# The odd batch's early part: 27 units beside the even batch's closing chain, where it was 19 units beside its attention

## The chip, the cores and the metric

The kernel runs on one core of a Trainium2 chip. The metric is the device time of one execution in microseconds, the median of several runs. TensorE does the matrix products and the transposes, VectorE (DVE) and ScalarE (ACT) the elementwise work and reductions, GpSimd (POOL) a few sums, and SyncE (SP) issues the DMAs. Each engine works through its own list of instructions in order, and they meet at semaphores.

## The reference, cut to what matters

Four batches of 512 tokens by 128 channels pass four layers in float32. Each layer is followed by a residual add and a layer norm:

```python
x = _layernorm(x + _L0_attn_ref(x, ...))   # 16 heads of 8 channels, softmax over 512 keys
x = _layernorm(x + _L0_ffn_ref(x, ...))    # 8 heads, 8 gated experts, causal softmax
x = _layernorm(x + _L1_attn_ref(x, ...))   # gated linear attention, one head
x = _layernorm(x + _L1_ffn_ref(x, ...))    # mixture of 8 experts, top 2
```

The change touches the first layer alone: `q = rmsnorm(x Wq + bq)`, `k` likewise, `attn = softmax(q k^T * scale)`, `out = (attn v) Wo + bo`.

## The kernel before, in words

**Stages and pairs.** The stages are called l0, ffn, gla and moe, for the four layers. Batches go in pairs, an even and an odd one. `two_by_two` says what stands beside what: ahead of a loop of two passes, l0 of batch 0 runs alone; in the loop follow l0_odd beside ffn of the even batch, gla of the even beside ffn of the odd, gla of the odd beside moe of the even, and, in the first pass only, l0 of batch 2 beside moe of batch 1. The last moe runs alone behind the loop. Two stages with the same scratch tiles never run together.

**Units.** Every stage is written, for each engine, as a generator that stops at each `yield`; what lies between two yields is a unit. `unit_order` merges the units of the two stages into one written order, equal for all engines, by `UNIT_TIMES` and the factors in `PACE`. Nothing is reordered on the chip: an engine that waits in one unit holds up everything behind it, of both stages.

**l0.** An even batch's l0 has 16 units of prelude (projections and splits of both batches of its pair) and then l0 units 0 to 113. The 16 heads form four groups of four. For each head and each tile of 128 queries there is a score matmul, 128 by 512 (L702, recorded as L639, the helper `mm`), and VectorE's maximum over the keys (`m_tok`, L1373). After the 16 tiles of a group TensorE transposes the maxima (L708), VectorE splits them into three bfloat16 parts (`m_row`, L1379 to L1385), and SP stores them to DRAM (L424) and loads them as three more rows of the stack of queries (L428), from which the scores are computed a second time, transposed and with the maximum taken off (75 rows, not 72). ScalarE exponentiates those (`probs_a`, L1055), TensorE multiplies them with the values (eight matmuls, 128 by 16), ScalarE copies the group's sums (`tiles_a`, L1059), TensorE transposes them (L644), VectorE normalizes (L1397, L1399). A group has SLOTS = 19 units: 16 tiles and 3 between groups. The second pass over a group begins LEAD = 27 units behind the first, so units 27 to 102 carry it, and from unit 76 on an even batch has only this second pass left. Units 103 to 106 end it.

**The closing chain**, units 107 to 113 of each batch: TensorE transposes the heads' outputs into bank A0, ScalarE copies them (L1066), TensorE applies `wo0`, VectorE adds the residual (L1411) and takes statistics (L1294, L1298), ScalarE computes the reciprocal deviation (L1015, L1017), VectorE scales (L1305), TensorE transposes the result, ScalarE copies it to `x_chan` (L1074) and raises `l0_done`. The ffn stage and l0_odd wait for it.

**The early part of the odd batch**, called the lead: `with_lead` runs, behind each unit of the even batch's l0 from index LEAD_FROM on, one unit of `l0(..., lead=True)` of the odd batch, EARLY of them. They are units 0 to EARLY-1 of the odd batch; l0_odd begins with unit EARLY. So far EARLY is 19, group 0's scores, their transpose and the store of their rows; the load into the stack (unit 21) is issued in l0_odd.

**Banks.** PSUM has eight banks. `s_bank` gives the bank of score n and how many maxima have to be done before it: with `first` (before the loop) three banks in turn, for batch 3 one bank, A0, so that each of its scores waits for the reduction of the one before. The moe stage uses banks 3 to 6 (B3 to B6).

**SP's order.** SP waits in order, too. At the end of moe's last matmuls it issues the load of 4 MB of expert weights for the next pass; in the last unit of moe's tail it stores that batch's output and waits for the store.

## Time and profile before

| | us |
|---|---|
| median of 3 runs (1223.08, 1230.67, 1224.84) | 1224.84 |
| the profiled execution | 1225.48 |
| its span, first to last instruction | 1223.70 |
| TensorE busy | 1091.9 |
| VectorE busy | 750.1 |
| ScalarE busy | 514.1 |
| first even l0 ends (x_chan copied) | 120.33 |
| second even l0 ends | 710.84 |

Times in the rows below are counted from the first instruction of the profiled execution. A duration of a matmul is from its start to the end of its drain, so two that follow one another overlap in the rows; how long one keeps TensorE is the distance to the next start.

### The profile page before, as it was taken

The page shows a single profiled execution, that of the slowest core. Times are in us where ns is not written, and L with a number is a line of the kernel's source. Part 1 is how long each engine was busy: PE and PEld are TensorE (multiplying, and loading weights), DVE is VectorE, ACT ScalarE, POOL GpSimd, SP SyncE. Part 2 cuts the span into 40 slices and gives each one's busy share as a digit, 9 for nine tenths or more (in the row PEclk, how much of TensorE's full clock was granted, in tenths as well). Part 3 has the DMA queues.
Part 4 walks back from the last instruction along what each step waited for, and adds up shares of the span by engine and source line. Part 5 has one row for each costly group of instructions (what it writes and reads, how often), then busy time and mean ns, then how long its engine had stood idle before and what let it go on. Part 6 is the DMA issues. An engine that isn't in the chain of part 4 may idle for free.

```text
span 1223.7 us, 17077 instructions
## 1 busy us (share of the span) xinstructions
PE 1091.9 (89%) x4696; PEld 541.5 (44%) x4696; DVE 750.1 (61%) x1759; ACT 514.1 (42%) x1069; POOL 30.8 (3%) x31
## 2 busy tenths in 40 slices
PE   3886999998989989997889769999989999899896
PEld 2122434443446644653333234445444675456443
DVE  4775776535667756847655548664448686486512
ACT  3254346553333315235356532655451432242343
POOL 2000000000100000000000001000001000000000
PEclk8589999999989998999999979999998999899898
DMA  3614000000010001003300320000001000100000
GB/s 95 192 47 180 1 2 2 2 1 1 1 70 1 1 20 51 2 17 90 111 21 22 117 80 2 2 1 2 1 1 69 2 2 1 69 1 1 12 1 9
DMA packets 20163, 39.73 MB, mean 32 GB/s; under 512 B 3623, under 2 KB 15655, under 8 KB 19031
## 3 DMA queue, kind: packets, MB, share of 16 engines
q1 hardware_dynamic: 20060, 38.51, 9.7%
q8 instruction: 47, 0.77, 0.3%
q14 instruction: 56, 0.45, 0.1%
HBM read 30.91 MB, written 7.59 MB: 31 GB/s over the span
## 4 chain that ended last, share of the span: by engine, by line
PE 79%; DVE 11%; issue 4%; ACT 3%; DMA 2%; SPq 0%; DVEq 0%; ACTq 0%
PE bank L639 73%; DVE m_tok L1373 4%; PE bank L828 3%; PE bank L644 2%; DMA experts<-w_in 1%; ACT probs_a L1055 1%; DVE tiles_b L1713 1%; DVE tiles_b L1502 1%; DVE x_tok L1305 0%; DMA k_scr<-probs_a 0%; DVE ln_st_a L1294 0%; ACT tiles_b L1225 0%; DMA region<-k_scr 0%; DVE tiles_a L1305 0%; DVE tiles_a L1348 0%
## 5 line engine op out<-in xcount | busy, mean ns | idle before, releaser
L639 PE MATMUL bank<-region 128*128 128x128 f32 (+3 forms) x1120 | 251.6, 338 | 41.4 <-DVE m_tok L1373 16.2
L1373 DVE TENSOR_REDUCE m_tok<-bank 128x1 f32<-128x512 f32 x256 | 170.2, 686 | 109.1 <-PE bank L639 108.2
L1055 ACT ACTIVATE probs_a<-bank 128x512 f32<-128x512 f32 x256 | 148.1, 597 | 195.9 <-PE bank L639 195.3
L639 PEld LDWEIGHTS bank<-region 128*128 128x128 f32 (+2 forms) x1120 | 124.5, 150 | 199.2 <-DVE m_tok L1373 85.8
L1218 ACT ACTIVATE probs_b<-bank,b1c 128x512 f32<-128x512 f32 x128 | 87.8, 687 | 163.9 <-PE bank L639 163.7
L1502 DVE TENSOR_TENSOR tiles_b<-bank,tiles_b 128x512 f32<-128x512 f32 x128 | 88.2, 689 | 96.3 <-PE bank L639 96.3
L639 PE MATMUL bank<-tiles_b,experts 128*128 128x512 f32 x256 | 136.0, 613 | 2.0 <-DVE tiles_b L1502 1.9
L639 PE MATMUL bank<-x_chan,experts 128*128 128x512 f32 x256 | 136.7, 617 | 0.0
L639 PE MATMUL bank<-probs_b,experts 128*128 128x512 f32 x256 | 134.2, 606 | 1.7 <-ACT tiles_b L1225 1.6
L639 PE MATMUL bank<-experts,x_chan 128*128 128x512 f32 x256 | 115.6, 594 | 0.2
L1128 ACT ACTIVATE p_ring<-p_ring,f_negmax 128x128 f32<-128x128 f32 (+3 forms) x128 | 71.5, 558 | 88.5 <-DVE f_negmax L1475 87.5
L639 PE MATMUL bank<-f_k,f_q 128*128 128x128 f32 (+3 forms) x256 | 97.7, 465 | 7.5 <-DVE f_negmax L1475 5.6
L1456 DVE COPY_PREDICATED vals<-oh,bank 128x512 f32<-128x512 uint32 x112 | 79.9, 724 | 39.1 <-ACT vals L1105 23.4
L1475 DVE CUSTOM_DVE_ANT_0 p_ring<-bank,cut_row 128x128 f32<-128x128 f32 (+3 forms) x128 | 62.5, 488 | 39.5 <-PE bank L639 37.1
L639 PE MATMUL bank<-gmT,pick_wide 128*128 128x512 f32 x128 | 81.0, 633 | 5.4 <-DVE tiles_b L1502 3.7
L639 PE MATMUL bank<-probs_a,vaug 128*16 128x512 f32 x512 | 69.4, 614 | 3.4 <-DVE tiles_a L1399 1.7
L639 PEld LDWEIGHTS bank<-experts,x_chan 128*128 128x128 f32 x256 | 47.7, 189 | 54.8 <-issue 33.3
L639 PEld LDWEIGHTS bank<-probs_b,experts 128*128 128x128 f32 x256 | 47.1, 194 | 55.4 <-issue 43.6
L1121 ACT ACTIVATE probs_b<-bank 128x128 f32<-128x128 f32 (+3 forms) x128 | 55.1, 430 | 38.3 <-PE bank L828 37.8
L1706 DVE TENSOR_TENSOR tiles_b<-bank,tiles_b 128x512 f32<-128x512 f32 x32 | 22.1, 689 | 72.5 <-PE bank L639 64.3
L639 PEld LDWEIGHTS bank<-x_chan,experts 128*128 128x128 f32 x256 | 48.6, 199 | 38.0 <-issue 33.4
L828 PE MATMUL bank<-ident,p_ring 128*128 128x128 f32 x320 | 59.4, 284 | 1.4 <-ACT probs_b L1121 1.1
(214 smaller groups left out, 1123.1 us busy)
## 6 DMA issues: line engine op xcount, KB each, us to landing
experts<-w_in SPq DMA_DIRECT2D x4, 2048.0 KB, 7.7
region<-q_scr SPq DMA_DIRECT2D x16, 288.0 KB
region<-k_scr SPq DMA_DIRECT2D x16, 288.0 KB
experts<-ve_in SPq DMA_DIRECT2D x2, 2048.0 KB, 7.6
experts<-oe_in SPq DMA_DIRECT2D x2, 2048.0 KB, 12.8
k_scr<-probs_a SPq DMA_DIRECT2D x6, 384.0 KB, 4.2
k_scr<-p_ring SPq DMA_DIRECT2D x6, 384.0 KB, 8.4
x_tok<-x_in SPq DMA_DIRECT2D x4, 256.0 KB, 3.3
```

Source lines behind the costliest of these rows:

```text
L639: return pe.matmul(o, lhsT=l, rhs=r, start=start, stop=stop, skip_group_check=True)
L644: last = pe.transpose(dst[:, t * P:(t + 1) * P], src(t), w["ident"][:])
L828: last = pe.transpose(bank[B5][:, kt * P:(kt + 1) * P], p_ring[:, g % P_RING, kt * P:(kt + 1) * P], w["ident"][:])
L1055: act.activation(probs_a[:, j % RING_A, :], bank[st_bank(batch, first, j)[0]][:], ACT.Exp).then_inc(s["st_exp"], 1)
L1121: act.activation(probs_b[:, g % RING, 0:n], bank[B5][:, 0:n], ACT.Copy).then_inc(s["f_back"], 1)
L1128: act.activation(p, p, ACT.Exp, scale=-1.0, bias=f_negmax[:, t, h:h + 1], accum_out=f_den[:, t, h:h + 1]).then_inc(s["f_exp"], 1)
L1218: act.activation(probs_b[:, i % RING, :], bank[B3 + i % 2][:], ACT.Relu, bias=w["b1c"][:, i:i + 1]).then_inc(s["relu"], 1)
L1373: dve.tensor_reduce(m_tok[:, n:n + 1], bank[s_bank(batch, first, u, n)[0]][:], AX.X, ALU.max).then_inc(s["s_max"], 1)
L1456: dve.copy_predicated(v, oh[:, heads, e].bitcast(U32).unsqueeze(2).to_broadcast([P, HF, FD]), bank[ve_bank(i)][:].rearrange("p (h k) -> p ...
L1475: dve.tensor_tensor_reduce(p_ring[:, g % P_RING, 0:n], bank[B3][:, 0:n], w["cut_row"][:, S - n:S], -1.0, 3.4e38, ALU.add, ALU.min, f_negma ...
L1502: dve.tensor_tensor(tiles_b[:, c % 2, :], bank[B4][:], tiles_b[:, 3 + duo % 2, :], ALU.mult).then_inc(s["g_in"], 1)
L1706: dve.tensor_tensor(tiles_b[:, 2 + e % 3, :], bank[B5][:], tiles_b[:, e % 2, :], ALU.mult).then_inc(s["moe_mul"], 1)
```

## The change

The odd batch's early part has 27 units. It begins with unit 87 of the even batch's l0 and ends with its last, 113, so that units 20 to 26 of it stand beside the closing chain. Eight scores of group 1 move from l0_odd into it, l0_odd begins with unit 27, and the load of group 0's rows into the stack moves into the early part. In the first of these scores TensorE also waits for all of the even batch's exponentials. For batch 3, scores 16 to 23 go to bank B7, still one at a time. The constants' load before the loop keeps its place in the even batch alone. The four tables in `PACE`, which decide how the units of two stages are merged, have other factors.

```diff
-EARLY = SLOTS
+EARLY = LEAD
-LEAD_FROM = 2 * PRELUDE + 4 + GROUPS * SLOTS
+LEAD_FROM = 2 * PRELUDE + 4 + L0_UNITS + 2 + LN_UNITS - EARLY
 PACE = {
-    ("l0_odd", "ffn"): (1.0330, [(8, 1.371), (20, 1.000), (20, 0.609), (20, 0.809), (20, 0.683), (2, 1.163), (5, 1.201)],
+    ("l0_odd", "ffn"): (1.0538, [(20, 1.074), (20, 0.609), (20, 0.598), (20, 0.683), (2, 1.163), (5, 1.201)],
...
-    ("l0", "moe"): (1.0027, [(6, 1.010), (6, 0.659), (4, 1.004), (27, 0.760), (13, 1.357), (13, 1.182), (14, 1.000), (13, 1.033), (13, 1.142), (14, 1.000), (2, 0.641), (5, 0.846)],
-        [(3, 0.894), (8, 0.542), (11, 1.000), (11, 0.438), (11, 1.097), (11, 0.709), (12, 1.001), (3, 1.000), (5, 0.984)]),
+    ("l0", "moe"): (1.0646, [(6, 0.971), (6, 0.188), (4, 1.004), (27, 1.011), (13, 1.357), (13, 1.177), (14, 1.000), (13, 1.033), (13, 1.142), (14, 1.414), (2, 0.641), (5, 0.846)],
+        [(3, 0.549), (8, 0.197), (11, 1.000), (11, 0.438), (11, 1.097), (11, 0.403), (12, 1.001), (3, 0.997), (5, 0.511)]),
...
-                        if first and g == 0:
+                        if first and g == 0 and not lead:
                             load_tokens(at, par, b)
...
             if first:
                 return B3 + n % 3, n - 2
-            if batch[1] == 3:
-                return A0, n
+            if batch[1] == 3 and n < LEAD - 3:
+                return (A0 if n < GROUP * T else B7), n
...
                             pe.wait_ge(s["m_rows"], at("m_rows", g))
+                        if i == 0 and g and lead:
+                            pe.wait_ge(s["st_exp"], counter((batch[0], batch[1] - 1))("st_exp", H0 * T))
                         mm(bank[to][:], stack[0:PROD_ROWS, 0, h, t * P:(t + 1) * P],
```

## Rows read from the trace of the kernel before

**Rows 1.** The page, part 1: TensorE's busy time, share and instructions.
```profile
PE 1091.9 (89%) x4696; PEld 541.5 (44%) x4696; DVE 750.1 (61%) x1759; ACT 514.1 (42%) x1069; POOL 30.8 (3%) x31
```

**Rows 2.** Stretches: length, each engine's busy time, granted clock, DMA share, GB/s.
```profile
109.70:120.80 11.10, 3.64 (x24) 2.52 (x20) 3.61 (x15) 2.29 (x5) 1.26 (x1) 0.88 0.26 74
120.80:163.00 42.20, 42.19 (x118) 19.20 (x119) 32.09 (x49) 14.44 (x25) 2.08 (x2) 0.95 0.00 1
163.00:205.00 42.00, 38.73 (x222) 17.62 (x221) 26.17 (x69) 26.35 (x67) 2.04 (x2) 1.00 0.01 3
670.70:692.10 21.40, 17.75 (x78) 6.21 (x74) 12.62 (x20) 11.06 (x21) 0.00 (x0) 1.00 0.09 29
692.10:701.30 9.20, 6.90 (x39) 1.98 (x39) 4.59 (x12) 5.13 (x10) 0.00 (x0) 1.00 0.63 222
701.30:716.60 15.30, 3.59 (x20) 2.52 (x21) 5.01 (x23) 2.20 (x6) 1.17 (x1) 0.74 0.61 220
```

**Rows 3.** In order of time, first closing: start, length, engine, line, operation, tiles.
```profile
91.95 1.05 PE L639 MATMUL bank<-probs_a,vaug 128*16 128x512 f32 x8
94.72 1.05 PE L639 MATMUL bank<-probs_a,vaug 128*16 128x512 f32 x8 [0.22 <-ACT probs_a L1055]
...
103.20 0.28 PE L708 MATMUL bank<-ident,m_tok 128*16 128x128 f32 x1 [0.89 <-DVE m_tok L1373]
104.39 0.28 DVE L1385 TENSOR_TENSOR m_row<-m_rest,m_row 16x128 bf16<-16x128 f32 x1
...
106.18 1.05 PE L639 MATMUL bank<-probs_a,vaug 128*16 128x512 f32 x8
108.72 1.05 PE L639 MATMUL bank<-probs_a,vaug 128*16 128x512 f32 x8 [0.96 <-ACT probs_a L1055]
...
114.68 0.69 DVE L1411 TENSOR_TENSOR x_tok<-bank,x_tok 128x512 f32<-128x512 f32 x1 [2.83 <-PE bank L639]
...
117.40 1.12 DVE L1305 TENSOR_SCALAR x_tok<-x_tok,ln_mv_a,ln_r_a 128x128 f32<-128x128 f32 x4 [0.60 <-ACT ln_r_a L1017]
118.58 1.12 PE L644 MATMUL bank<-ident,x_tok 128*128 128x128 f32 x4 [3.94 <-DVE x_tok L1305]
119.73 0.60 ACT L1074 ACTIVATE x_chan<-bank 128x512 f32<-128x512 f32 x1 [2.36 <-PE bank L644]
...
120.81 0.61 PE L639 MATMUL bank<-region 72*128 72x512 bf16 x1 [1.11 <-ACT x_chan L1074]
```

**Rows 4.** TensorE in order of time, first ffn stage: a score among value matmuls.
```profile
134.30 0.38 PE L639 MATMUL bank<-region 72*128 72x512 bf16 x1
134.52 2.74 PE L639 MATMUL bank<-experts,x_chan 128*128 128x512 f32 x6
```

**Rows 5.** VectorE in order of time, lead scores beside moe.
```profile
681.95 0.69 DVE L1373 TENSOR_REDUCE m_tok<-bank 128x1 f32<-128x512 f32 x1 [0.61 <-PE bank L639]
683.12 0.69 DVE L1373 TENSOR_REDUCE m_tok<-bank 128x1 f32<-128x512 f32 x1 [0.48 <-PE bank L639]
683.73 0.68 DVE L1706 TENSOR_TENSOR tiles_b<-bank,tiles_b 128x512 f32<-128x512 f32 x1
684.33 0.68 DVE L1713 TENSOR_TENSOR tiles_b<-tiles_b 128x512 f32<-128x512 f32 x1
684.93 0.69 DVE L1373 TENSOR_REDUCE m_tok<-bank 128x1 f32<-128x512 f32 x1
```

**Rows 6.** In order of time, second closing and the jump.
```profile
699.47 1.05 PE L639 MATMUL bank<-probs_a,vaug 128*16 128x512 f32 x8
...
702.30 0.29 DVE L1399 TENSOR_TENSOR tiles_a<-bank,m_rest 128x128 f32<-128x128 f32 x1
...
716.60 0.61 PE L639 MATMUL bank<-region 72*128 72x512 bf16 x1 [6.40 <-issue]
```

**Rows 7.** Stretches of 2 us, as in the second group: the clock.
```profile
118.00:120.00 2.00, 1.12 (x4) 0.72 (x4) 0.52 (x3) 0.27 (x1) 0.00 (x0) 0.56 0.00 0
124.00:126.00 2.00, 2.00 (x5) 0.81 (x5) 1.97 (x2) 1.11 (x2) 0.00 (x0) 0.74 0.00 0
```

More of the change, by code:

```diff
@@ L118 @@
 PACE = {
-    ("l0_odd", "ffn"): (1.0330, [(8, 1.371), (20, 1.000), (20, 0.609), (20, 0.809), (20, 0.683), (2, 1.163), (5, 1.201)],
-        [(1, 0.778), (9, 1.000), (16, 0.886), (16, 1.000), (2, 0.973), (24, 1.000), (22, 1.002), (44, 1.000), (2, 0.813), (5, 1.449)]),
-    ("gla", "ffn"): (1.0201, [(3, 1.376), (10, 1.585), (11, 0.903), (1, 0.583), (16, 0.434), (20, 0.900), (8, 0.787), (5, 1.022)],
-        [(1, 0.498), (9, 1.019), (16, 0.975), (16, 1.010), (2, 0.738), (24, 1.000), (22, 0.663), (22, 2.084), (22, 1.000), (2, 1.286), (5, 8.620)]),
-    ("gla", "moe"): (1.0378, [(3, 1.230), (10, 1.535), (11, 1.125), (1, 0.938), (16, 0.559), (20, 1.000), (8, 1.197), (5, 1.619)],
[3 rows of a table removed]
+    ("l0_odd", "ffn"): (1.0538, [(20, 1.074), (20, 0.609), (20, 0.598), (20, 0.683), (2, 1.163), (5, 1.201)],
+        [(1, 0.752), (9, 1.009), (16, 0.886), (16, 1.000), (2, 1.036), (24, 1.000), (22, 0.701), (22, 1.000), (22, 1.005), (2, 0.716), (5, 1.954)]),
+    ("gla", "ffn"): (1.0201, [(3, 1.376), (10, 1.584), (11, 0.923), (1, 0.599), (16, 0.428), (20, 0.921), (8, 0.767), (5, 1.046)],
+        [(1, 0.732), (9, 1.019), (16, 0.999), (16, 0.969), (2, 0.167), (24, 1.000), (22, 0.695), (22, 2.084), (22, 1.000), (2, 1.252), (5, 25.782)]),
+    ("gla", "moe"): (1.0383, [(3, 1.249), (10, 1.537), (11, 1.133), (1, 0.751), (16, 0.559), (20, 1.000), (8, 1.197), (5, 1.619)],
[3 rows of a table added]
 }
```

2 rows, old and new, of the table PACE are left out of this document.

## The prediction

> **What bounds the kernel now.** I read the page first, then busy times by stretch, then the instructions in order of time around the two places where the odd batch's early part runs. TensorE is busy 89% of the span [rows 1]. The stretches say where that holds: beside the first ffn stage it is full, 42.19 of 42.20 us, and nearly full in the 42 us behind it; in the even batch's closing chain it does 3.64 of 11.10 us, and in the second closing with the jump back to the loop's start 3.59 of 15.30 us [rows 2]. So a score matmul costs its whole time in the ffn stage and, as far as TensorE goes, nothing beside a closing chain. But that chain is a chain: TensorE, ScalarE and VectorE hand one tile to and fro, and every instruction of the odd batch that stands between two of its steps on VectorE lengthens it. The reader should see in [rows 3] that VectorE idles only briefly within the chain's second half: 2.72 us from the residual add to the scaling, of which 0.60 us is a wait for ScalarE.
>
> **What moves.** The early part ("lead") runs twice: before the loop, and at the end of the loop's first pass, beside the last moe stage. I count l0 units from 0 to 113; the last seven (107 to 113) are the closing. Before, lead units 0 to 18 stand beside units 76 to 94. After, 0 to 26 stand beside 87 to 113. Units 0 to 15 are the 16 scores of head group 0, unit 16 is the row-maximum work, 19 to 26 are eight scores of group 1 that l0_odd no longer has. No instruction is added or dropped. SP's store of the row maxima moves with unit 16, its load back into the stack moves ahead of the stage, to unit 108.
>
> **What the ffn stage gets back.** A score there pushes the next matmul by 0.22 us (134.30 to 134.52, [rows 4]); eight are 1.8 us, and the stage has no cover for them. The first stands in the half-clock stretch and costs 0.2 us more. Behind 163 us the stage idles 3.3 of 42 us [rows 2], some of it on the single score bank; seven fewer scores fall there by the new order of units (count of the order that the tables give), for which I take 0.4 us. Together 2.4 us, twice: **-4.8 us**. Ends: -2 (no idle is saved and ScalarE's exponentials, now beside the projections, cost some back) and -8 (all of the 3.3 us goes too, and a little more, in one stage and half in the other).
>
> **The first end (before the loop).** Here lead scores rotate over three banks. Four units with scores take 2.77 us (91.95 to 94.72), four without 2.54 us (106.18 to 108.72) [rows 3]: the pairing costs little wherever it stands. What moves is unit 16: its wait and its row work (103.20 to 104.67) leave the middle of the attention and now stand on VectorE before the last normalization, which they and the last two reductions hold up by about 1.3 us; against it some 1.8 us are saved upstream (that wait, and a group change without scores). Net -0.5, ends -2 and +1.5. In the closing, the score of lead unit 21 is issued behind the output projection and its reduction stands ahead of the residual add: about 0.4 us to land and 0.69 us to reduce, **+1.1**. The reductions of units 22 and 23 stand between the statistics and the scaling: 1.3 us where 0.60 us was idle, **+0.7**. Sum of this end **+1.3 us**, before l0_done, which the ffn stage waits for. The three reductions behind the scaling run beside the transpose and ScalarE's copy.
>
> **The second end (beside moe).** Here the lead scores share one bank (A0, then B7): a score can't start until the one before is reduced. The reductions begin 1.17 us apart when nothing stands between (681.95 to 683.12), and 1.81 us when an expert's weighing and adding do (683.12 to 684.93) [rows 5]; so VectorE has about 0.5 us to spare in each turn, and what exceeds that is paid. Before, the 16 scores took 21.4 us, and moe's matmuls filled TensorE to 17.75 us of it [rows 2].
> - Units 76 to 86 lose their scores: eleven sixteenths of 21.4 are 14.7 us. What is left for TensorE is eight scores of the even batch at 0.22, two value blocks at 1.0, a transpose at 0.6, and five moe units of two matmuls at about 0.43 each (six take 2.74, [rows 4]), with one row matmul 9.2 us; I take 9.5. **-5.2**.
> - Units 87 to 102 now carry 16 turns of 1.2 us, 19.2 us. Into them falls the end of moe by the new order: its last weighing and two additions (2.2 us), its residual add and statistics (1.9), its scaling (1.1); each less 0.5, 3.6 us. Together 22.8, against about 15.0 before (the last 6.7 us of the first stretch and 8.3 us behind 692.1). **+7.8**.
> - From the last score to the normalization: landing 0.4, reduction 0.7, transpose 0.4, row work 1.2, normalization 0.55, is 3.3 us; before 2.2 (about 700.4 to 702.59, [rows 6]). **+1.1**.
> - In the closing: +1.1 as above, and +1.3 where unit 23's score has to wait for unit 22's reduction, so that both and a landing stand before the scaling. Behind the transpose TensorE has two more scores, the second waiting for the reduction of the first, before it can jump: **+1.2**. The jump itself (6.40 us without work before 716.60, [rows 6]) stays.
> Sum of this end **+7.3 us**. Ends: +2, if ScalarE and TensorE had been the slower part in 692 to 701 anyway, and +13, below.
>
> SP: the store of the even batch's output, with its wait, now stands ahead of the row store, and two refills ahead of the load back. The parts take a few us in all (1.4 us for a store of rows, 2.3 us for the output by the page), and the load is wanted only at the stage's start, over 10 us later. Cost nothing; if the cover went (the 4 MB expert load in front of it), TensorE would wait at the stage's first score. The small shifts in the other stages' tables leave the counts by eight units equal within one: 0, ends -2 and +2.
>
> **Sum.** +1.3 +7.3 -4.8 = **+3.8 us**. The profiled execution took 1225.48 us (span 1223.70 and 1.78 around it), 0.64 above the median of the three runs shown, 1224.84. In its own frame 1229.3; against the median 1228.6, so **1229 us**.
>
> **Rivals.**
> *The clock holds.* In the first closing TensorE's clock falls from 2.4 to 1.2 GHz at about 118 us, while TensorE idles 3.94 us before the last transpose, and is back only in 124 to 126 us [rows 7]; about 4 us of matmuls run at half rate, 2 us lost. Three scores now fall into that idle time. If they hold the clock the sum is +1.8, 1227 us. Against: they come in its first microsecond or so, and what is left is again some 4 us. The Trainium skill (TensorE: Matmul & The Clock Gate, "Why this matters for your kernels") says to leave no long idle gap between bursts of matmuls, or the clock falls back; by that rule a better filled closing could keep it, and the sum would be 2 us lower. In the second closing the jump empties TensorE in any case. 12%.
> *The gap was free and the ffn stage opens.* If the reductions slip into waits that my count took for work, the first end costs 0, the second +2, and each ffn stage gives 5.5 (1.8 and the 3.3 of idle, and 0.4): -9, 1216 us. For it: VectorE is busy 12.62 of 21.4 us in the second lead stretch [rows 2]. Against: the turn of one bank counts there, not the share. 10%.
> *Slower: the one bank decides.* If in units 87 to 102 nearly every turn has something of moe or of the even batch between its reductions, a turn costs 1.8 us instead of 1.2: 16 times 0.6 is 9 to 10 us more, +13.5, 1238 us. It decides once VectorE has over 0.5 us of other work in most turns. For: TensorE executes in order, so a late score also holds back the even batch's next one. Against: by the order only three or four turns have moe's work. 10%.
> *The load back comes late.* The rows' load behind the expert load, some 3 us in one stage: 1232 us. 6%.
> The forecast itself, with its terms off by their usual amount: 62%.
>
> **Range and chances.** 1219 to 1237 holds the forecast with its bounds, the clock and the late load, and leaves out most of the two outer rivals. 1% is 12.2 us, about what this kernel's measurement can tell from none. Faster by more (below 1212.6) needs the open-stage rival and more on top, 4%; slower by more (above 1237.1) is most of the one-bank rival, 8%; within 1% 88%.
>
> **What would show it.** In the changed profile: the stretch from the last value block (108.72 before) to ScalarE's x_chan copy about 2 us longer in the first end, with L1373 reductions between L1298 and L1305; the same about 7 us later in the second; the first ffn stage's TensorE-full stretch shorter by about 2 us; the clock at half rate again as that stage begins. Wrong if: the second end comes out within 2 us of before (then turns were not what limited it), the clock stays up, or the ffn stages shrink by 4 us each.

## The result, and the profile after

The changed kernel takes **1241.63 us** (median of four runs, 1237.51 to 1246.44), the kernel before 1223.96 us (median of four, 1222.72 to 1230.67). The ratio is 1.0119, with a 95% interval of 1.0083 to 1.0156: slower, and outside the range of 1219 to 1237. The medians differ by 17.7 us; the ratio, in which the runs beside each other are compared, says 14.6. Differences below are of medians, where nothing else is said. The profiled execution of after is the slowest of its four (1246.44 us, span 1244.6); against the profiled execution of before it is 21.0 us longer, so the rows below show some 3 us more than the medians do.

The page of after, parts 1 and 2 (busy time, share and instructions; the granted clock in 40 slices, in tenths):

```profile
PE 1113.0 (89%) x4696; PEld 548.2 (44%) x4696; DVE 751.5 (60%) x1759; ACT 513.6 (41%) x1069; POOL 30.8 (2%) x31
...
PEclk8687899998989999998899959999999999899899
```

The instructions are as many as in [rows 1], and VectorE and ScalarE are as busy. TensorE is busy 21.1 us longer with the same 4696 matmuls: they ran slower, at a lower clock. Its idle time is as it was, 131.6 us where it was 131.8.

**Where the time went.** The copy into `x_chan` ends each layer. Its distances, in us (worked out from ScalarE's rows; "|" is "beside"):

| | before | after | difference |
|---|---|---|---|
| first l0 | 120.3 | 124.9 | +4.6 |
| l0_odd \| ffn, first pass | 173.7 | 174.6 | +0.9 |
| gla \| ffn, first pass | 152.6 | 150.7 | -1.9 |
| gla \| moe, first pass | 83.7 | 83.7 | 0 |
| **l0 \| moe** | **159.5** | **177.9** | **+18.4** |
| l0_odd \| ffn, second pass | 179.6 | 177.2 | -2.4 |
| gla \| ffn, second pass | 151.6 | 151.8 | +0.2 |

The rest (norms, gla beside moe, the last moe) adds up to +1.1. So one stage holds nearly all of it. Where in it? The row transposes mark the ends of its five groups of scores: four groups of the even batch, then group 0 of the odd one. From before, ScalarE's copies and TensorE's transposes in order of time:

```profile
550.69 0.60 ACT L1206 ACTIVATE x_chan<-bank 128x512 f32<-128x512 f32 x1 [0.34 <-PE bank L644]
...
599.25 0.28 PE L708 MATMUL bank<-ident,m_tok 128*16 128x128 f32 x1
...
668.21 0.28 PE L708 MATMUL bank<-ident,m_tok 128*16 128x128 f32 x1 [0.57 <-DVE m_tok L1373]
...
692.14 0.28 PE L708 MATMUL bank<-ident,m_tok 128*16 128x128 f32 x1 [0.57 <-DVE m_tok L1373]
...
710.24 0.60 ACT L1074 ACTIVATE x_chan<-bank 128x512 f32<-128x512 f32 x1 [2.36 <-PE bank L644]
```

And from after (L710 is the L708 of before, L1076 its L1074, L1375 its L1373, L1307 its L1305):

```profile
554.39 0.60 ACT L1208 ACTIVATE x_chan<-bank 128x512 f32<-128x512 f32 x1 [0.33 <-PE bank L644]
...
606.76 0.28 PE L710 MATMUL bank<-ident,m_tok 128*16 128x128 f32 x1
...
631.49 0.27 PE L710 MATMUL bank<-ident,m_tok 128*16 128x128 f32 x1
...
655.85 0.27 PE L710 MATMUL bank<-ident,m_tok 128*16 128x128 f32 x1
...
682.14 0.27 PE L710 MATMUL bank<-ident,m_tok 128*16 128x128 f32 x1
...
718.85 0.38 PE L710 MATMUL bank<-ident,m_tok 128*16 128x128 f32 x1 [1.37 <-DVE m_tok L1375]
...
732.26 0.60 ACT L1076 ACTIVATE x_chan<-bank 128x512 f32<-128x512 f32 x1 [3.63 <-PE bank L644]
```

From the first copy's end to the fourth transpose it is 116.9 us before and 127.2 after: **+10.2 us before the early part has begun**. Nothing of its new place stands in this stretch. Part of it is work moved forward: by the new order two units of moe more are done ahead of the fourth transpose, some 1.7 us (an estimate: four matmuls at 0.43 us, from [rows 4]). From there to the last copy's end it is 42.6 and 50.7: **+8.1 us**, where the forecast had +6.1 (its +7.3 without the 1.2 behind the copy).

The stretches of after at a lower clock (length, busy time of TensorE, its weight loads, VectorE, ScalarE and GpSimd, granted clock, DMA share, GB/s):

```profile
82.00:100.00 18.00, 16.43 (x56) 3.37 (x57) 4.65 (x12) 8.23 (x16) 0.00 (x0) 0.53 0.53 200
112.00:134.00 22.00, 15.81 (x46) 8.66 (x44) 14.70 (x36) 5.05 (x10) 1.26 (x1) 0.53 0.16 41
586.00:596.00 10.00, 5.52 (x10) 2.12 (x11) 2.92 (x6) 1.37 (x2) 0.00 (x0) 0.66 0.80 216
618.00:630.00 12.00, 10.89 (x26) 2.94 (x25) 4.10 (x7) 4.80 (x9) 0.00 (x0) 0.57 0.00 0
712.00:746.00 34.00, 21.52 (x61) 9.79 (x61) 21.16 (x54) 7.09 (x15) 1.26 (x1) 0.55 0.25 90
```

Half of full clock (0.50) is 1.2 GHz. At the same times the kernel before has 0.81, 0.84, 1.00, 1.00 and 0.85. Added up over the span by stretches of 2 us, the clock was at its lower level for 119 us before and for 182 us after.

**The two closings.** After, first closing, in order of time:

```profile
111.63 0.28 PE L710 MATMUL bank<-ident,m_tok 128*16 128x128 f32 x1 [1.17 <-DVE m_tok L1375]
...
113.30 0.29 DVE L1401 TENSOR_TENSOR tiles_a<-bank,m_rest 128x128 f32<-128x128 f32 x1
...
115.68 2.07 PE L639 MATMUL bank<-wo,tiles_a 128*128 128x128 f32 x8 [0.32 <-ACT tiles_a L1068]
...
118.22 0.69 DVE L1375 TENSOR_REDUCE m_tok<-bank 128x1 f32<-128x512 f32 x1 [2.13 <-PE bank L639]
118.83 0.68 DVE L1413 TENSOR_TENSOR x_tok<-bank,x_tok 128x512 f32<-128x512 f32 x1
...
120.86 1.25 DVE L1375 TENSOR_REDUCE m_tok<-bank 128x1 f32<-128x512 f32 x2
...
122.03 1.11 DVE L1307 TENSOR_SCALAR x_tok<-x_tok,ln_mv_a,ln_r_a 128x128 f32<-128x128 f32 x4
```

The reader should see the three places that the forecast named: the row work holds the normalization (111.63 to 113.30), a reduction stands ahead of the residual add (118.22), two stand ahead of the scaling (120.86). The output projection takes 2.07 us where it took 1.16: the clock was at half rate here from 113 us on, some five microseconds earlier than before the change (by stretches of 1 us: 0.50 in 113 to 114, where the kernel before has 1.00 up to 118).

After, second closing and what leads up to it:

```profile
699.86 0.69 DVE L1375 TENSOR_REDUCE m_tok<-bank 128x1 f32<-128x512 f32 x1 [0.48 <-PE bank L639]
...
701.04 0.69 DVE L1375 TENSOR_REDUCE m_tok<-bank 128x1 f32<-128x512 f32 x1 [0.49 <-PE bank L639]
...
708.59 1.48 DVE L1715 TENSOR_TENSOR tiles_b<-tiles_b 128x512 f32<-128x512 f32 x2
...
710.73 0.39 PE L639 MATMUL bank<-region 72*128 72x512 bf16 x1 [1.64 <-DVE m_tok L1375]
...
720.62 0.29 DVE L1401 TENSOR_TENSOR tiles_a<-bank,m_rest 128x128 f32<-128x128 f32 x1
...
737.59 1.03 PE L639 MATMUL bank<-region 72*128 72x512 bf16 x2 [3.55 <-issue]
```

The turns of the single bank are 1.18 us apart, with VectorE waiting 0.48 us in each, as in [rows 5]; when moe's additions come between (708.59), TensorE waits 1.64 us for a free bank. The jump empties TensorE for 3.55 us where [rows 6] has 6.40, since two scores still stood behind the transpose.

### The profile page after: what moved, and what is told of

Its sections match the earlier page's. It is cut to its first block, busy times and chain, and to the rows that moved or that the text cites. A ratio compares the mean times of both kernels' runs of the same rounds, so it can differ in the third digit from the quotient of the medians.

```text
span 1244.6 us, 17042 instructions
## 1 busy us (share of the span) xinstructions
PE 1113.0 (89%) x4696; PEld 548.2 (44%) x4696; DVE 751.5 (60%) x1759; ACT 513.6 (41%) x1069; POOL 30.8 (2%) x31
## 4 chain that ended last, share of the span: by engine, by line
PE 78%; DVE 10%; issue 4%; ACT 3%; DMA 3%; SPq 0%; DVEq 0%; ACTq 0%
PE bank L639 73%; DVE m_tok L1375 4%; PE bank L830 3%; PE bank L644 2%; DMA experts<-w_in 1%; DVE tiles_b L1504 1%; DMA k_scr<-probs_a 1%; ACT probs_a L1057 1%; DMA region<-k_scr 1%; DVE x_tok L1307 1%; ACT f_q L1095 0%; DVE tiles_b L1715 0%; DVE ln_st_a L1296 0%; ACT tiles_b L1227 0%; DVE tiles_a L1307 0%
## 5 line engine op out<-in xcount | busy, mean ns | idle before, releaser
L639 PE MATMUL bank<-region 128*128 128x128 f32 (+3 forms) x1120 | 259.5, 346 | 46.2 <-DVE m_tok L1375 25.6
L1375 DVE TENSOR_REDUCE m_tok<-bank 128x1 f32<-128x512 f32 x256 | 170.2, 686 | 115.6 <-PE bank L639 113.2
L639 PE MATMUL bank<-x_chan,experts 128*128 128x512 f32 x256 | 140.0, 631 | 5.1 <-DMA region<-k_scr 5.1
L639 PE MATMUL bank<-probs_b,experts 128*128 128x512 f32 x256 | 137.5, 620 | 2.6 <-ACT tiles_b L1227 2.5
L639 PE MATMUL bank<-probs_a,vaug 128*16 128x512 f32 x512 | 72.5, 640 | 2.6 <-ACT probs_a L1057 1.4
L1708 DVE TENSOR_TENSOR tiles_b<-bank,tiles_b 128x512 f32<-128x512 f32 x32 | 22.0, 689 | 73.1 <-PE bank L639 68.0
```

The costliest lines, as they stand in the source:

```text
L639: return pe.matmul(o, lhsT=l, rhs=r, start=start, stop=stop, skip_group_check=True)
L1375: dve.tensor_reduce(m_tok[:, n:n + 1], bank[s_bank(batch, first, u, n)[0]][:], AX.X, ALU.max).then_inc(s["s_max"], 1)
L1708: dve.tensor_tensor(tiles_b[:, 2 + e % 3, :], bank[B5][:], tiles_b[:, e % 2, :], ALU.mult).then_inc(s["moe_mul"], 1)
```

## The experiments

Ratios are to runs of the kernel before beside the same kernels; its median there was 1224.43, 1225.61, 1225.37 and 1225.36 us in the four groups of runs. "The table" is `PACE["l0", "moe"]`, the order of l0 beside moe.

### One half of the change at a time

**e1_table_only.** The kernel before with the new table and nothing else.

```diff
-    ("l0", "moe"): (1.0027, [(6, 1.010), (6, 0.659), (4, 1.004), (27, 0.760), ...
+    ("l0", "moe"): (1.0646, [(6, 0.971), (6, 0.188), (4, 1.004), (27, 1.011), ...
```

> The kernel before with one thing changed: the factors of the table for l0 beside moe are those of the changed kernel (early part as before, 19 units). Table theory: in the changed profile unit 73 of the second even batch's l0 comes 127.8 us after the x_chan copy that precedes that stage, against 117.5 us before, so the table costs about 10 us ahead of any part that the early part touches; this run should be near 1234 us, with the 10 us ahead of the third row transpose. Place theory (all of the loss is the early part's place beside the closing chain and the clock that falls with it): near 1224 us.

Measured: 1240.16 us (1236.65 to 1243.64), ratio 1.0122 [1.0081, 1.0163]. **The table alone costs 15.7 us**, with the early part where it was.

**e2_old_table.** The changed kernel with that table put back.

```diff
-    ("l0", "moe"): (1.0646, [(6, 0.971), (6, 0.188), (4, 1.004), (27, 1.011), ...
+    ("l0", "moe"): (1.0027, [(6, 1.010), (6, 0.659), (4, 1.004), (27, 0.760), ...
```

> The changed kernel with the old factors of the table for l0 beside moe, nothing else. Table theory: 1241.6 less about 10, near 1231 us, and what stays over the kernel before (about 7 us) lies in the two closings less what the ffn stages get back. Place theory: 1241 us.

Measured: 1234.79 us (1232.66 to 1235.65), 1.0081 [1.0055, 1.0106]: 6.8 us less than after. The head of the stage, up to the fourth row transpose, is as before again (118.4 us, was 116.9), but from there to the end it is 56.1 us, longer than after's 50.7. So the new table is bad in its head and right in its tail, for the new place.

**e3_ends_before.** The changed kernel, the 27 units beside units 80 to 106, so that none stands in the closing chain.

```diff
-LEAD_FROM = 2 * PRELUDE + 4 + L0_UNITS + 2 + LN_UNITS - EARLY
+LEAD_FROM = 2 * PRELUDE + 4 + L0_UNITS + 2 + LN_UNITS - EARLY - 7
```

> The changed kernel with the early part of 27 units begun 7 units earlier (even units 80 to 106, not 87 to 113), so that no score stands in a closing chain. Place theory, queue part: each closing loses the reductions between its steps, 2 to 4 us each, so 1234 to 1237 us; if the clock falls because TensorE has so little to do there, the closing's own idle time drops the clock again and only the queue part comes back. Table theory alone: 1241 us, as the table stays.

Measured: 1241.86 us (1241.41 to 1251.46), 1.0163 [1.0111, 1.0216]: no gain over after. Its profile has 184.4 us in l0 beside moe, against after's 177.9, and less in the stages around it.

**e4_both.** e2 and e3 together.

> The changed kernel with both: the old factors of the table for l0 beside moe, and the early part begun 7 units earlier. If the two causes add: about 1224 to 1227 us; the eight scores moved out of the full ffn stages (2 times 1.8 us) should then show as a gain over the kernel before, down to 1221 us, unless the clock or the single bank take it back.

Measured: 1229.53 us (1222.65 to 1236.86), 1.0042 [1.0016, 1.0068]. With the old table, keeping out of the closing chain is worth 5.3 us (1234.79 less 1229.53; 4.8 by the ratios); with the new one it was worth nothing. Table and place depend on each other.

### Which part of the table

**e7_splice.** The changed kernel; in l0 beside moe, the old order up to the 88th l0 unit (here and in the three kernels that follow, units of l0 are counted with the prelude), the new one behind it. The two units of moe that the new order has ahead at that place are put in there, so this head holds the same work as after's, in another order.

```diff
+    cut = lambda o: [i for i, t in enumerate(o) if t == "a"][SPLICE_AT - 1] + 1
+    head, tail = old[:cut(old)], new[cut(new):]
+    return head + ["b"] * missing + tail
```

> The changed kernel with the order of units of l0 beside moe spliced: up to the 88th l0 unit of the stage the order of the old table, behind it that of the new one, so that moe is still done early in the tail. Theory that the table's two halves act apart: the head as in the old table (fourth row transpose 117 to 118.5 us behind the x_chan copy, not 127), the tail as in the changed kernel (50.8 us from there to the end, not the 56.1 of the old table): the stage takes 168 to 170 us, and the run 1230 to 1232 us. If the tail is short only because the head had already done more of moe: tail near 56, 1235 us.

Measured: 1232.98 us (1231.63 to 1237.78), 1.0063 [1.0039, 1.0086]: **8.7 us less than after (6.9 by the ratios), by the head's order alone**. Its fourth transpose comes at 119.7 us of the stage, 7.4 us earlier than after's. Over the kernel before it stands by 7.4 us (7.7 by the ratio): that is the early part's new place with the order of the old head, which the forecast had at +3.8.

Three kernels then take the new order into the kernel before, one part each: of l0 units 0 to 15 (the prelude), of 16 to 87 (the groups of scores), and of 88 on.

```diff
+        due = max(done, now if NEW_FROM <= n < NEW_TO else was)
+        order += ["b"] * (due - done) + ["a"]
```

> The kernel before, with the new table's order of l0 beside moe for l0 units 0 to 15 of the stage alone (the prelude: projections and splits), the old order behind. New order there: two moe units more ahead of the splits (10 done, not 8, at the seventh l0 unit) and one more at the end of it. In the profile of the run with the whole new table the first row transpose comes 50.8 us behind the x_chan copy against 48.0. Theory that the prelude holds a share of the head's cost: 1227 to 1228 us. Theory that all comes from the scores' units: 1225 us.

Measured: 1231.15 us (1222.72 to 1234.3), 1.003 [1.0003, 1.0057], +5.8 at the median and +3.7 by the ratio, where 2 to 3 were expected.

> The kernel before, with the new order for l0 units 16 to 87 of the stage alone (the scores of all four groups), old order in the prelude and in the tail. In the run with the whole table the stretch from first to fourth row transpose takes 75.3 us against 68.9 before, some of it at half clock (612 to 622 us), of which filling matmuls brought back 2.4. Theory that the moe units come bunched there (24 to 34 in fourteen l0 units) and then leave the one-bank turns bare: most of the head's cost, 1230 to 1232 us. Theory that it is the prelude or the tail: 1225 to 1227 us.

Measured: 1227.07 us (1226.09 to 1235.25), 1.0013 [0.9991, 1.0034], +1.7 (+1.6 by the ratio): a miss. It was to be the main part.

> The kernel before, with the new order from l0 unit 88 of the stage on alone (moe's last ten units and its norm earlier), head as before. In the run with the whole new table the tail took 48.4 us against 42.6. Theory that the tail's order is right only for the later early part and costs about 6 us with the early part in its old place: 1230 to 1232 us. Theory that the tail was long only because the head put it off balance: 1225 us.

Measured: 1231.76 us (1229.82 to 1237.11), 1.0033 [1.0009, 1.0058], +6.4 (+4.0 by the ratio), as expected. The three add up to 13.9 us of the table's 15.7 by the medians, but to 9.3 of 14.9 by the ratios; in this group single runs of the kernel before lie between 1219.6 and 1234.0. Not even the medians' sum means that each part costs in the whole table what it costs alone, as their profiles show.

The head of the stage in pieces, in us (worked out from TensorE's rows, one profile each):

| | before | e7 | e13 | e14 | after |
|---|---|---|---|---|---|
| copy's end to the first transpose | 48.0 | 49.8 | 53.5 | 51.1 | 51.8 |
| to the second | 20.7 | 20.7 | 20.7 | 20.7 | **24.7** |
| to the third | 24.3 | 24.3 | 24.3 | 24.4 | 24.4 |
| to the fourth | 23.9 | 24.9 | 23.9 | 26.2 | 26.3 |

**The second piece is a matter of the clock.** Between these two transposes e14 and after have the same instructions in the same order (11 units of moe among 19 of l0). TensorE in order of time, first after, then e14, at the place where they part:

```profile
616.95 0.61 PE L639 MATMUL bank<-region 72*128 72x512 bf16 x2 [0.79 <-DVE m_tok L1375]
617.40 1.18 PE L639 MATMUL bank<-probs_b,experts 128*128 128x512 f32 x2
618.37 1.06 PE L639 MATMUL bank<-region 72*128 72x512 bf16 x2
...
616.79 0.61 PE L663 MATMUL bank<-region 72*128 72x512 bf16 x2 [0.79 <-DVE m_tok L1397]
617.23 1.02 PE L663 MATMUL bank<-probs_b,experts 128*128 128x512 f32 x2
618.10 0.60 PE L663 MATMUL bank<-region 72*128 72x512 bf16 x2
```

And the two pieces as stretches, after and e14, with the columns of [rows 2]:

```profile
606.76:631.49 24.73, 21.87 (x59) 7.39 (x59) 13.03 (x22) 9.48 (x15) 0.00 (x0) 0.79 0.00 1
606.60:627.28 20.68, 17.40 (x59) 6.37 (x59) 13.04 (x22) 9.26 (x15) 0.00 (x0) 1.00 0.00 1
```

In after the clock falls to half at 618 us and is back at 629; in e14 it stays up. This costs 4.0 us, more than half of the 7.4 us between e7's head and after's. The other profiles with the whole new table and no matmuls added here (e1, e3, e6, e8) have 24.7 to 24.8 us and 0.79, too. Why the clock falls there and not in e14 isn't shown: from 612 to 618 us TensorE is busy 4.43 of the 6 us in both. The last piece holds twelve units of moe by the new order and ten by the old; e7 has twelve there as well and takes 24.9 us, so 1.4 of after's 26.3 are order.

**The first piece, in e13.** By the order that the tables give, the new one lets 10 units of moe pass ahead of l0's seventh to eleventh unit, the old one 8; so between the projections and the first scores one unit of moe less is left to fill the time in which the stack is stored and loaded. TensorE in order of time, of e13 (L663 is the helper `mm`):

```profile
581.16 2.04 PE L663 MATMUL bank<-x_chan,experts 128*128 128x512 f32 x2 [5.17 <-DMA region<-k_scr]
```

Stretches around it, of e13, with the columns of [rows 2]:

```profile
576.00:581.00 5.00, 0.00 (x0) 0.00 (x0) 1.90 (x4) 0.00 (x0) 0.00 (x0) 0.94 0.55 158
581.00:591.00 10.00, 9.12 (x14) 3.28 (x15) 4.24 (x7) 2.06 (x3) 0.00 (x0) 0.50 0.92 267
591.00:601.00 10.00, 9.28 (x16) 3.10 (x15) 5.61 (x10) 0.69 (x1) 0.00 (x0) 0.51 0.12 41
```

The same wait in after, and what the kernel before has in its place, TensorE in order of time:

```profile
589.91 2.05 PE L639 MATMUL bank<-x_chan,experts 128*128 128x512 f32 x2 [5.10 <-DMA region<-k_scr]
...
577.14 1.02 PE L986 MATMUL bank<-ident,r_tok 128*16 128x128 f32 x4 [5.51 <-DVE r_tok L1699]
```

The kernel before doesn't wait for the load in this stage, but it waits as long for VectorE's `r_tok`, the values of moe's router, which the new order has ready in time. So the standstill is exchanged, not added. The first piece as a stretch, before and e13:

```profile
551.29:599.25 47.96, 38.76 (x112) 17.20 (x113) 34.83 (x87) 19.93 (x34) 1.27 (x1) 0.93 0.44 127
549.26:602.73 53.47, 44.56 (x113) 18.80 (x113) 35.59 (x87) 19.95 (x34) 1.27 (x1) 0.81 0.39 114
```

TensorE is idle for 9.2 us in the one and 8.9 in the other; the 5.5 us are busy time at the lower clock. Behind its standstill e13 runs at 1.2 GHz for some 20 us, of which TensorE is busy 18.4; the kernel before does so for some 5 us and after for some 4. So e13's 5.5 us are no piece of after's head, which loses at half clock elsewhere. The Trainium skill (TensorE: Matmul & The Clock Gate, "HAM oscillation — how this bites in real kernels") describes the pattern, a burst of matmuls, a wait for a DMA, and the next burst at half clock; these rows agree.

**The tail, in e15.** From the fourth transpose to the copy's end e15's profile has 48.2 us against 42.6 before, TensorE 2.8 us longer busy at a mean clock of 0.83 (was 0.98) and 2.7 us longer idle. Which waits make up the idle time stays open.

### The single bank

**e8_two_banks.** The changed kernel; batch 3's scores 10 to 23 alternate between B4, which moe has left by then, and A0 or B7, each waiting for the reduction before the last.

```diff
-                return (A0 if n < GROUP * T else B7), n
+                if n < 10:
+                    return A0, n
+                return B4 if n % 2 else (A0 if n < GROUP * T else B7), n if n == 10 else n - 1
```

> The changed kernel where batch 3's scores 10 to 23 alternate between two banks (B4, which moe no longer uses there, with A0 and then B7), so that a score starts while the one before is reduced. One-bank theory: beside the end of moe and in the closing a turn costs 1.2 to 1.4 us and nothing else fills TensorE; with two banks it costs 0.7 to 0.9, so the second end is 4 to 6 us shorter, 1236 to 1238 us. If the turns are hidden in the chain's own waits: within 1 us of 1241.6.

Measured: 1233.63 us (1229.63 to 1238.31), 1.0056 [1.0031, 1.0081], 8.0 us less than after. VectorE in order of time, of e8:

```profile
703.45 1.48 DVE L1717 TENSOR_TENSOR tiles_b<-tiles_b 128x512 f32<-128x512 f32 x2
704.85 2.56 DVE L1377 TENSOR_REDUCE m_tok<-bank 128x1 f32<-128x512 f32 x4
707.32 0.68 DVE L1748 TENSOR_TENSOR x_tok<-bank,x_tok 128x512 f32<-128x512 f32 x1
```

Behind moe's additions four reductions follow with no wait, 0.64 us each; after has 1.17 us from one to the next there. In this profile, though, the stage is only 3.5 us shorter; the rest of the 8 us lies in stages that the edit doesn't touch.

**e9_splice_two.** e7 and e8 together.

> The changed kernel with two of the earlier edits together: the spliced order of l0 beside moe (alone 1233.0 us, 8.6 less than the changed kernel) and two banks for batch 3's scores from 10 on (alone 1233.6, 8.0 less). If the two act on different stretches (head of the stage, and its tail), they add: 1226 us, about 2.5 to 8 below the splice alone, with the tail from the fourth row transpose near 48 us. If the gain of the two banks was the clock's phase and not the bank, the run stays at 1232 to 1233 us.

Measured: 1227.13 us (1223.46 to 1231.29), 1.001 [0.9989, 1.0032]. **The two gains nearly add up** (8.7 and 8.0 us alone): 14.5 of the 17.7 us are gone (13.4 of 14.6 by the ratios), and what is left can't be told from the kernel before. The long early part beside the closing is level only with the second bank; with one bank it costs the 7.4 us of e7. The kernel before has one bank for its sixteen early scores as well, and no run gives it two. So it isn't shown how much of the second bank's gain takes back what the change added, and how much the kernel before would have gained, too.

**e11_both_two.** e4 with two banks for scores 16 to 23.

> The kernel with the old table of l0 beside moe and the early part ended ahead of the closing chain (1229.5 us), and in it batch 3's scores 16 to 23 alternating between banks B7 and B4. They stand at units 99 to 106, directly before the last normalization, each a turn of one bank of about 1.4 us. One-bank theory: 7 turns lose 0.5 us each, 3 to 4 us less, 1226 us. If VectorE's own work sets the pace there: 1229 us.

Measured: 1226.66 us (1222.9 to 1237.1), 1.0015 [0.9985, 1.0045]: 2.9 us less than e4, and level with the kernel before too.

**e12_held.** e7 with two banks from score 12; the early part begins at unit 84, stands still beside 108 to 110, and its last three units stand beside 111 to 113, behind the scaling.

```diff
+    plan = {u: 1 for u in range(closing - 23, closing + 1)}
+    plan.update({closing + 4: 1, closing + 5: 1, closing + 6: 1})
```

> As the run with splice and two banks, but the early part begins three units earlier (even unit 84), takes one unit with each even unit up to 107, stands still beside 108 to 110, and takes its last three beside 111 to 113; two banks from score 12 on. So no reduction stands between the projection by wo and the scaling in either closing. By the forecast's terms (1.1 and 0.7 to 1.3 us in each of two closings) 3 to 4 us less than that run, less about 1 for three more scores in the attention: 2 to 3 us less. If the closing's length is set by the clock at half rate: no difference.

Measured: 1228.8 us (1227.03 to 1230.77), 1.0022 [1.0006, 1.0037]. This was to show that the reductions in the chain cost 2 to 3 us; it came out 1.7 us above e9. The rows show them there, but taking them out of the chain's middle gave nothing back in the median.

### The other tables, and the clock

**e10_gla_tables.** The kernel before with the two new gla tables. After's first gla stage is 1.9 us shorter in its profile, and that was to be explained.

> The kernel before with the new factors of the two tables of gla (gla beside ffn, gla beside moe) and nothing else. Reading so far: the stage of gla beside ffn takes 152.0 us in runs with the old table and 150.1 us on average in runs with the new one, so this run should be 3 to 5 us below before, 1220 to 1222 us. If that difference comes from where those runs' clock stood and not from the table: within 1 us of before.

Measured: 1225.22 us (1222.68 to 1230.06), 0.9994 [0.997, 1.0018]: nothing. In its profile the first gla stage is 152.3 us, as before. The stage is shorter with the long early part all the same: 148.8 to 151.7 us in those eleven profiles, 151.6 to 152.6 in the seven others. VectorE and ScalarE are as busy in it (104.0 and 52.9 us both in before and in e4, which has the shortest); the mean clock in the stage is 0.97 in before and 1.00 in e4.

**The clock by itself.** Three kernels add matmuls whose results nothing reads, to keep TensorE at its clock. e5 is e1 with two bf16 score matmuls more in each of units 22 to 31 (where e1's clock falls, at 612 us); e6 is after, e16 is e9, with such matmuls in units 102 to 113.

```diff
+                    for _ in range(2 if not first and par == 0 and 22 <= u < 32 else 0):
+                        mm(bank[A2][:], stack[0:PROD_ROWS, 0, 0, 0:P], stack[0:PROD_ROWS, 1, 0, :])
```

```diff
+                    for _ in range(2 if par == 0 and 102 <= u else 0):
+                        mm(bank[B6][:], stack[0:PROD_ROWS, 0, 0, 0:P], stack[0:PROD_ROWS, 1, 0, :])
...
+                for _ in range(3):
+                    for _ in range(3 if par == 0 else 0):
+                        mm(bank[B6][:], stack[0:PROD_ROWS, 0, 0, 0:P], stack[0:PROD_ROWS, 1, 0, :])
+                    yield
```

> The kernel before with the new table for l0 beside moe (1240.2 us when run alone), and in units 22 to 31 of the second even batch two more bfloat16 score matmuls each, into bank A2, whose results nothing reads: 20 matmuls of 0.22 us, 4.4 us of TensorE time, put where the profile of the table run has TensorE waiting 0.6 to 0.8 us per turn and the clock then at half rate from 612 to 622 us. Clock theory: the half-rate stretch goes and the stage's second row transpose comes up to 4 us earlier than 75.5 us behind the x_chan copy; 1236 us. Order theory (the waits themselves cost the time, the clock nothing): the added matmuls cost 0 to 2 us, 1240 to 1242 us, whether or not the half-rate stretch goes.

Measured: 1240.18 us (1238.22 to 1242.85), 1.0113 [1.0066, 1.016]; e1 had 1240.16. The same stretch of e1, without the extra matmuls:

```profile
602.00:628.00 26.00, 23.14 (x68) 7.59 (x67) 14.28 (x26) 10.46 (x17) 0.00 (x0) 0.80 0.01 1
```

and of e5, with them:

```profile
602.00:628.00 26.00, 24.45 (x92) 9.07 (x92) 15.56 (x29) 11.01 (x18) 0.00 (x0) 1.00 0.01 2
```

The clock held, and the second transpose came at 73.1 us of the stage against 75.5, but the kernel's time didn't move. The piece between the first two transposes took 23.2 us, where e1 has 24.7 and e14, at full clock without added matmuls, 20.7: the 20 added matmuls took more than half of the gain for themselves.

> The changed kernel with matmuls whose results nothing reads in the late units of both even batches: two bfloat16 score matmuls of 0.22 us in each of units 102 to 113 and three more in each of units 109 to 111, into bank B6. They fall where TensorE waits. Clock theory: of the 51 us at half rate around the two ends (20.5 and 30.7 us in the profiled run) a good part goes, the projection by wo takes 1.16 us again and not 2.07, and the ffn stage begins at full rate: 3 to 8 us less, 1234 to 1238 us. Queue theory: the time is lost to turns of one bank and to reductions between the closing's steps, so nothing is gained and up to 3 us are added, 1242 to 1245 us.

Measured: 1239.92 us (1237.25 to 1241.98), 1.0111 [1.0067, 1.0156]: 1.7 us less than after, within its runs.

> The run with the spliced order and two banks (1227.1 us), with the matmuls added in the late units of both even batches that nothing reads (as in the run with filling on the changed kernel, which was 1.7 us under it and 3.6 us shorter in the first end in its profile, within scatter). If these hold the clock: 2 to 4 us less, 1223 to 1225 us, level with or below the kernel before. If they only fill: 1227 us.

Measured: 1228.3 us (1223.85 to 1236.88), 1.0022 [0.9993, 1.0051]: 1.2 us more than e9, a miss. Holding the clock in one place by extra matmuls was worth nothing in any of the three. This prices the clock and the filling together, not the clock alone.

## Why the prediction was wrong

Step by step, by its own terms:

- **The tables, valued at 0: the step that failed.** The prediction compared the other stages' orders by eight units and found them equal within one; for l0 beside moe it counted only the units from 76 on. That stage's first 76 units have no term in its sum at all. There the new order has 10 units of moe where the old had 8 (ahead of l0's unit 8, counted with the prelude), and 27 where it had 25 (ahead of 32). The head came out 10.2 us longer in the profile, some 1.7 of it moe's work moved forward; the same work in the old head's order takes 7.4 us less there and 8.7 less in the medians (e7). Of the 7.4, 4.0 are the first group of scores at half clock (same instructions, 20.7 us in e14 and 24.7 in after), 1.4 the last piece and 2.0 the prelude and first scores. The second end's terms took moe's shorter rest from the new order as given; what it cost to have it done earlier had no term. Without this step the change measures +7.4 (e7, 1232.98 us), inside the stated range.
- **The second end, +7.3: right in kind, near in size.** Units 76 to 86 took 9.6 us longer than the same place of before did up to its first early reduction (12.9 us from 682.14 to 695.08, against 3.3), where 9.5 was taken for them. The sixteen reductions of units 87 to 102 begin within 23.0 us, from 695.08 to 718.10; the forecast had 22.8 for sixteen turns, and these are fifteen distances. From the normalization to the copy's end it is 12.2 us against 8.5, +3.7 where +2.4 stood; the projection's eight matmuls at half clock (2.07 us) are 0.9 of that. The tail's +1.2 was wrong in sign: from the copy's end to the first score behind the jump it is 4.7 us, was 5.8; with two scores still standing there TensorE idles 3.55 us instead of 6.40.
- **The first end, +1.3.** Measured +4.6 in this pair of profiles. The row work's hold on the normalization is +1.6 (forecast 1.3), the closing +2.9 (forecast 1.8, the rest is clock), and the saving upstream of 1.8 isn't there: the last value block starts at 108.87, was 108.72, with the clock at 0.53 from 82 to 100 us where before had 0.81. But this part scatters: seven profiles with the order of before end their first l0 at 116.9 to 124.9 us (mean 119.4), five with the order of after (and no extra matmuls) at 120.4 to 124.9 (mean 121.9). By the means it is +2.5.
- **The ffn stages, -4.8: there, and somewhat smaller.** From copy to copy, l0_odd beside ffn is 0.8 us shorter in the first pass and 3.2 in the second (means of five profiles with after's early part, after, e2, e7, e8 and e9, and six with before's, none of them with added matmuls). Of these, the start of the first stage takes 0.7 back (126.12 is 1.2 us behind the copy, was 0.5: the first score waits for the early part's last reduction, `[0.96 <-DVE m_tok L1375]`), and the shorter gap gave 1.0 of the second. That leaves some 1.5 and 2.2 us for the scores themselves, 3.7 in all. The table for l0_odd beside ffn is new as well and wasn't run by itself, so its share is not known.
- **The other stages' tables, 0: right for the two of gla** (e10); that of l0_odd beside ffn is not separated.
- **SP, 0: right.** The rows' load is issued at 722.46 and TensorE is back at 737.59 by itself.

The rivals. *The clock holds* was wrong the other way. The scores that now fall into the closing didn't keep the clock; it fell earlier (at 113 us) and, in the second end, stood at half rate from 714 to 744, where no row shows TensorE idle for more than 2.0 us ahead of the jump. The rule on idle gaps that the prediction weighed didn't decide here. The Trainium skill (TensorE: Matmul & The Clock Gate, "A second HAM failure mode: psum-queue depth-cycling") has another case, where many short idle times between groups of matmuls make the clock go to and fro. The short idle times are here, in turns of 1.2 us; but this trace has the clock fall once and stay low for 30 us, not go to and fro. *The one bank decides* (1238 us) gave a time near the measured one by luck, for its mechanism isn't there: of the 15 distances from reduction to reduction up to 718.10, eleven are 1.17 to 1.52 us and only four 1.95 to 2.64, and their sum of 23.0 us is near the forecast's own 22.8. The bank's price became visible only in e8 and e9, 5.9 to 8.0 us, as something that could be saved; that it was added by the change isn't shown. *The ffn stage opens* (5.5 us less in each) is refuted by the distances above, and *the load late* by the 15 us between its issue (722.46) and TensorE's return.

**What stays open.** Most of the clock's share. In one group of scores it is shown: 4.0 us, with instructions, order and waits the same. For the whole kernel it isn't. Within the runs of one kernel the time goes with the mean clock (after: 1237.51 us at 0.935, 1246.44 at 0.927), and after has 63 us more at half rate than before; but clock and time move together for either reason, and the three attempts to hold the clock gave 0, -1.7 and +1.2 us with the added matmuls' own time in them. What makes the clock fall at 618 us in the five profiles with the whole new table, and not in e14's, is open. So are the idle time in e15's tail, and why e8 gave 8 us in the median with 3.5 in its stage.

## What to carry to other kernels

When a change ships with new constants for a scheduler, cost the order that they give as an edit of its own, over the whole stage and unit by unit: here it was the larger part, and it was not about the part of the stage that the change was about. When a new order shows a new wait, look for the wait that it took away before calling it a cost: here 5.1 us for a load stood where 5.5 us for VectorE had been, and TensorE's idle time was the same. Compare the same instructions at either clock before saying what an order costs. And a handover through one bank that looks in balance has no slack: a second bank was worth 3 to 8 us, by the medians of three pairs of kernels.

## What the runs showed of the hardware that was not expected

- After nearly the same standstill of TensorE, the clock stayed low for very different times: behind 5.51 us (577.14, before, a wait for VectorE) for about 5 us of the matmuls that followed, behind 5.10 (after) for about 4, behind 5.17 (e13) for some 20.
- The same instructions in the same order up to the first `x_chan` took 116.9 to 124.9 us in seven kernels. A difference of 4 us in one stage of one profile is no finding in this kernel.
- The clock fell at 714 us in after and was back at 744; in 712 to 746 us TensorE was at work for 21.5 of the 34 us, with no long standstill ahead of them.
- The same matmuls in the same order, with TensorE busy 4.43 of the 6 us ahead in both, ran on at full clock in e14 and at half from 618 us in after: 20.7 and 24.7 us for the group.
- The time in which the jump to the loop's start leaves TensorE idle was 6.40 us with nothing behind the last transpose, and 3.55 with two scores there.
